# A ternary layer's weight sums made in the layer before it, and a mamba product made by VectorE from PSUM

## The diff under test

Layer A now carries the sums of |w| of layer B. Three SBUF buffers (ws, aliased with X2 and CE, which are idle then) receive the pieces; the loads stand in the sync queue between A's weight units, at u = 42 to 49 of a tile and at even u from 2 to 16 of the next, and wait for ScalarE's sum of the piece three before. ScalarE makes the sums with an Abs activation and its accumulated output: eight after each tile's norm, eight in the next tile's convolution, sixteen after the last tile.

exp(L) is written back into its PSUM bank; VectorE, no longer POOL, multiplies it by C into one of eight CE buffers, and the bank is free only after that. POOL keeps the decay of the state. In layer B, ScalarE makes Sign(w + thr) and VectorE combines it with the comparison w > thr by a minimum; POOL's comparison is gone, and there are six piece buffers instead of four. Layer D takes over the ring's semaphores.

```diff
+    U = Scope(nc, main, "pAw_")
+    X2 = U.sb("X2", [128, DI], BF16)
+    CE = [U.sb(f"CE{i}", [128, TILE], BF16) for i in range(8)]
+    U.close()
+    V = Scope(nc, main, "pAy_")
+    ws = [V.sb(f"ws{i}", [128, 1024], F32) for i in range(3)]
...
+    def load_piece(e, i, k):
+
+        if k % 16 == 0 or k == 48:
+            e.wait_ge(S["p_y"], 32 * (i + 1))
+            e.wait_ge(S["p_sU"], 4 * (i + 1))
+        if k >= 3:
+            e.wait_ge(S["a_ws"], k - 2)
+        e.dma_start(ws[k % 3][:], G["B_piece"](k)).then_inc(S["d_s%d" % (k % 3)], 16)
...
+                if i > 0 and u in range(2, 18, 2):
+                    load_piece(e, i - 1, 16 * (i - 1) + 8 + (u - 2) // 2)
+                if u >= 42:
+                    for k in ([16 * i + u - 42] if i + 1 < ntiles else [48 + 2 * (u - 42), 49 + 2 * (u - 42)]):
+                        load_piece(e, i, k)
...
+    def sum_piece(e, k):
+        e.wait_ge(S["d_s%d" % (k % 3)], 16 * (k // 3 + 1))
+        e.activation(ws[k % 3][:], ws[k % 3][:], AF.Abs,
+                     accum_out=G["acc"][:, k:k + 1]).then_inc(S["a_ws"], 1)
...
-        if n >= 2:
-            e.wait_ge(S["g_CE"], n - 1)
-        e.activation(eb[n % 2][:], expb[nth_eL(p) % 2][:, 0:TILE], AF.Exp, scale=-1.0).then_inc(S["a_E"], 1)
+        b = expb[nth_eL(p) % 2]
+        e.activation(b[:, 0:TILE], b[:, 0:TILE], AF.Exp, scale=-1.0).then_inc(S["a_E"], 1)
...
+                if i > 0 and c % 2 == 1:
+                    sum_piece(e, 16 * (i - 1) + 8 + c // 2)
...
+            for k in range(16 * i, 16 * i + (8 if i + 1 < ntiles else 16)):
+                sum_piece(e, k)
...
+    def old_share(e, i, p):
+
+        n = 16 * i + p
+        if p == 0:
+            e.wait_ge(S["a_pj"], 18 * i + 2)
+        e.wait_ge(S["a_E"], 48 * i + nth_eL(p) + 1)
+        if n >= 8:
+            e.wait_ge(S["p_y"], 2 * n - 14)
+        e.tensor_tensor(CE[n % 8][:].rearrange("p (j t) -> p j t", j=4),
+                        expb[nth_eL(p) % 2][:, 0:TILE].rearrange("p (j t) -> p j t", j=4),
+                        bcast(C2[:, (p // 4) * 128:(p // 4 + 1) * 128], [128, 4, 128], 1),
+                        ALU.mult).then_inc(S["v_CE"], 1)
...
+            for p in range(4):
+                old_share(e, i, p)
             e.wait_ge(S["p_ms"], 2 * i + 2)
             for m in range(32):
...
+                if m >= 2 and m % 2 == 0 and m // 2 + 3 < 16:
+                    old_share(e, i, m // 2 + 3)
...
     def exp_free(e, i, s):
+
         if s >= 2:
-            e.wait_ge(S["a_E"], 48 * i + s - 1)
+            p = [p for p in range(16) if nth_eL(p) == s - 2]
+            if p:
+                e.wait_ge(S["v_CE"], 16 * i + p[0] + 1)
+            else:
+                e.wait_ge(S["a_E"], 48 * i + s - 1)
...
-    def by_pool(m):
-
-        return m % 4 != 3
+    def signs(e, m):
+
+        e.wait_ge(S["d_s%d" % (m % NW)], 16 * (m // NW + 1))
+        if m >= 3:
+            e.wait_ge(S["v_tn"], m - 2)
+        e.activation(wsg[m % 3][:], ws[m % NW][:], AF.Sign, bias=thr[:, m // 32:m // 32 + 1]).then_inc(S["a_sg"], 1)
...
         for m in range(64):
-            if m >= 4:
-                e.wait_ge(S["v_rd"], m - 3)
-            e.dma_start(ws[m % 4][:], piece(m)).then_inc(S["d_s%d" % (m % 4)], 16)
-        for m in range(64):
-            if m < 4:
-                e.wait_ge(S["v_rd"], 61 + m)
-            else:
-                e.wait_ge(S["v_tn"], m - 3)
-            e.dma_start(ws[m % 4][:], piece(m)).then_inc(S["d_s%d" % (m % 4)], 16)
-            if m >= 5 and m % 2 == 1:
-                store_unit(e, (m - 5) // 2)
-        store_unit(e, 30)
-        store_unit(e, 31)
+            if m >= NW:
+                e.wait_ge(S["v_tn"], m - NW + 1)
+            e.dma_start(ws[m % NW][:], piece(m)).then_inc(S["d_s%d" % (m % NW)], 16)
+            if m >= 7 and m % 2 == 1:
+                store_unit(e, (m - 7) // 2)
+        for n in range(29, 32):
+            store_unit(e, n)
...
+            for fc in range(NFC):
+                if i == 0:
+                    signs(e, fc + 8)
...
-            e.scalar_tensor_tensor(ring[n % NS][:, (m % 2) * 1024:(m % 2 + 1) * 1024], ws[m % 4][:], thr[:, w:w + 1],
-                                   lt[:], ALU.is_gt, ALU.subtract).then_inc(S["v_tn"], 1)
+            e.scalar_tensor_tensor(ring[n % NS][:, (m % 2) * 1024:(m % 2 + 1) * 1024], ws[m % NW][:], thr[:, w:w + 1],
+                                   wsg[m % 3][:], ALU.is_gt, ALU.min).then_inc(S["v_tn"], 1)
```

More of the change, by code:

```diff
@@ L97, in phase_A @@
     Xd = [P.sb(f"Xd{i}", [128, 16 * 192], BF16) for i in range(2)]
-    X2 = P.sb("X2", [128, DI], BF16)
-    eb = [P.sb(f"eb{i}", [128, TILE], F32) for i in range(2)]
-    CE = [P.sb(f"CE{i}", [128, TILE], BF16) for i in range(4)]
     Rh = P.sb("Rh", [72, NH * 128], BF16)
@@ L154, in phase_A @@
                "p_pj a_pj a_cx v_cv a_cv a_dt v_dt p_ms v_ms a_bt p_gt a_gt p_hT v_X v_X2 p_sU v_st a_sb g_dec "
-               "p_E a_E v_M p_y a_y g_CE v_yg p_w p_o v_o")
+               "d_s0 d_s1 d_s2 a_ws p_E a_E v_M p_y a_y v_CE v_yg p_w p_o v_o")
     G["ring"] = [S["d_w%d" % k] for k in range(NS)], 16 * NU * ntiles // NS
+    def load_piece(e, i, k):
[5 more added lines that the diff above has]
+        e.dma_start(ws[k % 3][:], G["B_piece"](k)).then_inc(S["d_s%d" % (k % 3)], 16)
     def x_tile(i, c):
@@ L317, in act @@
             if i > 0:
-                e.wait_ge(S["g_CE"], 16 * i)
+                e.wait_ge(S["v_CE"], 16 * i)
             e.activation(C2[:], bank[1][:, 0:TILE], AF.Copy).then_inc(S["a_pj"], 1)
@@ L468, in x_decayed @@
             e.wait_ge(S["p_sU"], n)
+        if n > 0 and q == 0 and hh == 0:
+            e.wait_ge(S["a_ws"], 16 * i)
         ed = msb[:, 128 + q * 32 + 16 * hh:128 + q * 32 + 16 * hh + 16].rearrange("p (j f) -> p j f", f=2)
@@ L573, in pool @@
                 e.dma_start(wt[34:50], W[34:50]).then_inc(S["d_c5"], 16)
[L574 to L577, removed]
+            for q in range(NQ):
                 n = 4 * i + q
[L579 to L588, removed]
-                if m >= 4:
[L590 to L594, removed]
+                e.wait_ge(S["v_ms"], 2 * i + 1)
+                if n >= 1:
+                    e.wait_ge(S["v_st"], 2 * n)
+                    e.wait_ge(S["a_sb"], 2 * n)
+                sv = state[:].rearrange("p (j c) -> p j c", j=16)
+                e.tensor_tensor(sv, sv, bcast(msb[:, 256 + 16 * q:272 + 16 * q], [128, 16, 64], 2),
+                                ALU.mult).then_inc(S["g_dec"], 1)
     def norm_pe(e, i, j):
@@ L714, in pe @@
                 e.wait_ge(S["v_M"], 32 * i + m + 1)
-                e.wait_ge(S["g_CE"], 16 * i + m // 2 + 1)
+                e.wait_ge(S["v_CE"], 16 * i + m // 2 + 1)
                 if m % 2 == 0 and m >= 4:
@@ L727, in pe @@
                     op = e.matmul(dst, stateb[n % 2][:, j * 128:(j + 1) * 128],
-                                  CE[(16 * i + m // 2) % 4][:, (j % 4) * 128:(j % 4 + 1) * 128],
+                                  CE[(16 * i + m // 2) % 8][:, (j % 4) * 128:(j % 4 + 1) * 128],
                                   start=False, stop=True)
@@ L771, in pe @@
                     op.then_inc(S["p_w" if half == 0 else "p_o"], 1)
+    V.close()
     P.close()
-    return dict(sp=sp, act=act, dve=dve, pool=pool, pe=pe, end=[(S["v_o"], 8 * ntiles)])
+    return dict(sp=sp, act=act, dve=dve, pool=pool, pe=pe, end=[(S["v_o"], 8 * ntiles), (S["a_ws"], 64)])
 def norm_tensors(P, G):
@@ L852, in phase_B @@
     NS = 8
+    NW = 6
     P = Scope(nc, main, "pB_")
     xr = G["xr"]
-    W = nc.dram_tensor("B_W", [32, 128, 2048], F32, kind="ExternalInput").ap()
     b1T = nc.dram_tensor("B_b1T", [128, NFC], F32, kind="ExternalInput").ap()
@@ L864, in phase_B @@
     ring = [P.sb(f"ring{i}", [128, 2048], BF16) for i in range(NS)]
[L865 to L868, removed]
+    ws = [P.sb(f"ws{i}", [128, 1024], F32) for i in range(NW)]
+    wsg = [P.sb(f"wsg{i}", [128, 1024], BF16) for i in range(3)]
     tot = P.sb("tot", [128, 2], F32)
     thr = P.sb("thr", [128, 2], F32)
-    nthr = P.sb("nthr", [128, 2], F32)
     onesf = P.sb("onesf", [128, 128], F32)
@@ L877, in phase_B @@
     L["stat"] = [P.ps(f"stat{i}", [128, 512], F32) for i in range(2)]
-    S = P.sems("d_ini d_s0 d_s1 d_s2 d_s3 d_t0 d_t1 d_t2 d_t3 d_t4 d_t5 d_t6 d_t7 "
-               "v_ini v_rd v_sc p_sc g_lt v_lt v_tn a_xq p_st a_m2 v_var a_rs v_xn p_h a_h p_w p_o v_o")
+    S = P.sems("d_ini d_s0 d_s1 d_s2 d_s3 d_s4 d_s5 d_t0 d_t1 d_t2 d_t3 d_t4 d_t5 d_t6 d_t7 "
+               "v_ini v_sc p_sc a_sg v_tn a_xq p_st a_m2 v_var a_rs v_xn p_h a_h p_w p_o v_o")
     d_w, w0 = G["ring"]
-    def piece(m):
-        return W[m // 2][:, (m % 2) * 1024:(m % 2 + 1) * 1024]
+    piece = G["B_piece"]
     def unit_used(n):
@@ L948, in act @@
         e.wait_ge(S["d_ini"], 32)
+        e.wait_ge(S["v_sc"], 3)
+        for m in range(8):
+            signs(e, m)
         for i in range(ntiles):
             for fc in range(NFC):
```

(31 more changed lines are left out.)

## The program it belongs to

```python
# A: mamba, in its recurrent form (the kernel uses chunks of 128 steps)
A_bar = exp(A * dt)
Bu = B * (dt * x)
states = associative_scan(lambda l, r: (l_a * r_a, r_a * l_b + r_b), (A_bar, Bu))
y = einsum('bthpn,bthn->bthp', states, C) * silu(gate)
x = x + y @ w_out
# B: ternary
def _ternary(w):
    scale = maximum(mean(abs(w)), 1e-08)
    return clip(round(w / scale), -1.0, 1.0)
h = gelu(einsum('bsd,fd->bsf', ln(x), _ternary(W1)) + b1)
x = x + einsum('bsf,df->bsd', h, _ternary(W2)) + b2
```

## The kernel as it stood

| | |
|---|---|
| time, median of 3 | 2533.69 us (2532.94 to 2536.31) |
| profiled execution | 2542.24 us, span of its slowest core 2540.6 us |
| mamba layer | up to about 862 us of the span |
| first tile of the ternary layer | about 862 to 1232 us |
| PE, DVE, ACT, POOL busy | 1987.2, 1098.4, 845.7, 381.8 us |
| HBM read, written | 349.61 MB, 67.63 MB |

### Profiler output for the unedited kernel

One profiled execution on the slowest core, in us unless ns is written; L12 is line 12 of the kernel. 1 busy time (PEld: TensorE's weight loads), 2 busy tenths in 40 slices (PEclk: granted clock), 3 DMA queues, 4 the chain that ended last, 5 costly groups with the idle time before them and its releaser, 6 DMA issues.

```text
span 2540.6 us, 29802 instructions; the slowest of 8 cores (2513.2 to 2540.6 us)
## 1 busy us (share of the span) xinstructions
PE 1987.2 (78%) x9354; PEld 885.9 (35%) x9354; DVE 1098.4 (43%) x1555; ACT 845.7 (33%) x1379; POOL 381.8 (15%) x249
## 2 busy tenths in 40 slices
PE   3458968977968600774899998688888699999999
PEld 1123334434424200231344443233333244444444
DVE  6625675565575366556220201444555423131311
ACT  3426456466465100310314031343434331303110
POOL 5012412412412001676000000000000000000000
PEclk8768987977988855887999999799999799999999
DMA  9970430430420596998857673466400144545454
GB/s 141 133 138 25 130 88 17 134 92 9 134 67 18 163 284 189 259 256 232 185 174 160 193 188 114 112 116 91 92 1 1 42 150 149 182 150 181 151 177 147
DMA packets 105606, 334.38 MB, mean 132 GB/s; under 512 B 12680, under 2 KB 12976, under 8 KB 102320
## 3 DMA queue, kind: packets, MB, share of 16 engines
q1 hardware_dynamic: 96096, 289.80, 37.1%
q0 software_dynamic: 8736, 42.61, 12.8%
q10 hardware_dynamic: 624, 0.06, 0.0%
HBM read 349.61 MB, written 67.63 MB: 164 GB/s over the span
## 4 chain that ended last, share of the span: by engine, by line
PE 55%; DVE 13%; DMA 12%; issue 7%; ACT 7%; POOL 3%; another core or an unknown queue 1%; SPq 1%; DVEq 0%; ACTq 0%; POOLq 0%
PE pD_pkm L1601 13%; DMA pB_ws<-B_W 7%; PE pB_pkm L1065 7%; PE pD_pkm L1615 7%; PE pB_pkm L1050 6%; PE pAp_bank L606 4%; PE pC_bank L1413 3%; DVE pA_cvt L445 3%; PE pC_bank L1435 2%; PE pAp_bank L769 2%; PE pC_bank L1465 2%; POOL pB_wlt L973 2%; DMA A_wt_scr<-A_W 2%; PE pAp_bank L618 1%
## 5 line engine op out<-in xcount | busy, mean ns | idle before, releaser
L606 PE MATMUL pAp_bank<-pA_xn,pA_ring 128*128 128x512 bf16 x1088 | 273.9, 410 | 102.7 <-DMA pA_ring<-A_wt_scr 59.7
L1601 PE MATMUL pD_pkm<-pD_xn,pD_wu 128*128 128x512 bf16 x1536 | 334.2, 381 | 14.6 <-DVE pD_xn L838 14.6
L1065 PE MATMUL pB_pkm<-pB_hb,pB_ring 128*128 128x512 bf16 x1024 | 235.5, 394 | 56.8 <-DVE xr L1025 35.4
L1050 PE MATMUL pB_pkm<-pB_xn,pB_ring 128*128 128x512 bf16 x1024 | 236.3, 394 | 45.7 <-DVE pB_ring L1015 45.7
L1601 PEld LDWEIGHTS pD_pkm<-pD_xn,pD_wu 128*128 128x128 bf16 x1536 | 150.7, 98 | 198.0 <-issue 18.2
L606 PEld LDWEIGHTS pAp_bank<-pA_xn,pA_ring 128*128 128x128 bf16 x1088 | 109.6, 103 | 258.6 <-issue 155.7
L1577 DVE TENSOR_TENSOR pD_hb<-pD_gs,pD_pkm 128x512 bf16<-128x512 bf16 x96 | 66.0, 687 | 268.8 <-PE pD_pkm L1601 258.9
L973 POOL TENSOR_SCALAR pB_wlt<-pB_ws,pB_nthr 128x1024 bf16<-128x1024 f32 x48 | 138.1, 2891 | 253.0 <-DVE pB_thr L996 198.1
L1065 PEld LDWEIGHTS pB_pkm<-pB_hb,pB_ring 128*128 128x128 bf16 x1024 | 102.6, 101 | 189.2 <-issue 77.7
L1615 PE MATMUL pD_pkm<-pD_hb,pD_wd 128*128 128x512 bf16 x768 | 166.4, 379 | 0.0
L1050 PEld LDWEIGHTS pB_pkm<-pB_xn,pB_ring 128*128 128x128 bf16 x1024 | 102.7, 101 | 178.5 <-issue 67.8
(11 more groups left out here) (194 smaller groups left out, 2705.2 us busy)
## 6 DMA issues: line engine op xcount, KB each, us to landing
pB_ws<-B_W SPq DMA_DIRECT2D x128, 512.0 KB, 6.3
pA_ring<-A_wt_scr SPq DMA_DIRECT2D x200, 256.0 KB, 2.7
pB_ring<-B_wt_scr SPq DMA_DIRECT2D x96, 512.0 KB, 4.1
pD_wu<-D_wgu_scr SPq DMA_DIRECT2D x96, 512.0 KB, 4.1
pD_wd<-D_wd_scr SPq DMA_DIRECT2D x32, 768.0 KB, 5.2
B_wt_scr<-pB_ring SPq DMA_DIRECT2D x32, 512.0 KB, 7.5
D_wgu_scr<-D_wgu POOLq DMA_DIRECT2D x4, 3072.0 KB, 27.1
C_W_scr<-C_W POOLq DMA_DIRECT2D x5, 2048.0 KB, 24.3
```

The lines of the kernel that those rows point to most:

```text
L606: op = e.matmul(dst[:, 0:TILE], ring[n % NS][:, k * 128:(k + 1) * 128], xn[:, k * TILE:(k + 1) * TILE], start=(k == 0), stop=(k == KC - 1))
L1050: op = e.matmul(pkm[(40 * i + fc) % 6][:, 0:TILE], ring[n % NS][:, (fc % 2) * 1024 + k * 128:(fc % 2) * 1024 + (k + 1) * 128], xn[i % 2][: ...
L1065: op = e.matmul(pkm[(40 * i + 32 + dm) % 6][:, 0:TILE], ring[n % NS][:, f * 128:(f + 1) * 128], hb[:, fc * TILE:(fc + 1) * TILE], start=(f ...
L1601: op = e.matmul(bank(m)[:, 0:TILE], wu[n % NU][:, half * 1024 + k * 128:half * 1024 + (k + 1) * 128], xn[i % 2][:, k * TILE:(k + 1) * TILE ...
```

## Measured

The edit saved 3.6% of the run time.

The changed kernel took 2441.53 us, the median of four runs (2440.54 to 2444.11), against 2534.07 us of the kernel before, also four runs (2532.94 to 2536.31): a ratio of 0.9635, with a 95% interval of 0.9619 to 0.9652, or 92.5 us faster. Its profiled execution took 2440.54 us with a span of 2438.9 us on its slowest core, again core 6. The two profiled spans differ by 101.7 us, more than the medians, because the profiled execution of before lay 8 us above its median.

What follows compares the result with a forecast made beforehand. The prediction took the ternary layer's sums and rounding to be bound by DMA. Its sum was 2534 - 140 (ternary layer) + 65 (mamba layer) = 2459, rounded to 2458 us, range 2400 to 2500.

Steps and rivals of the forecast that it cites:

- The removed stretch: Ternary layer, 64 sum pieces at 276 GB/s: this stretch disappears, about 115 us; 27 us of norm and thresholds stay.
- The rounding: Ternary layer's rounding stage: keeps its bytes but runs at 276 GB/s instead of 237, 196 us from 228; 25 us off.
- The combination on VectorE: Ternary layer's rounding: POOL's slow comparison goes, so VectorE loses its partner at 1.75 us per piece.
- ScalarE's sums in the convolution: Mamba layer's convolution: eight sums per tile, about 1.07 us each against 0.9 us idle per chunk; roughly 10 us added.
- The sums between tiles: Mamba layer, between tiles, mostly behind the norm: the other sums add 3 us each time.
- The last sixteen pieces behind the last tile: End of mamba layer: sixteen pieces go through three buffers, the last weight units queue behind them; 15 us added.
- All the sums together: Mamba layer: the sums in the convolution, between tiles and after the last tile, forecast as 34 us added.
- The product of exp(L) and C on VectorE: Mamba layer: 64 products of 0.69 us move to VectorE from POOL's 1.16 us; 35 us added.
- the longer hold of the PSUM bank in the inner loop: Mamba inner loop: bank held until the product is made, half of VectorE's 44 us lands on the chain; 22 us.
- the first four products of a tile: Mamba layer, each tile: these products delay the tile's first exponents by 3 us; 12 us in all.
- The strongest counter-case: Mamba inner loop: longer bank hold adds over 1.1 us to each of 128 steps, 145 us; 2545 us; chance slower 0.05.

## Afterwards

### Why the prediction was right, and where its sizes were off

The change makes the kernel 92.5 us faster (ratio 0.9635) because the first pass over the ternary weights, 64 loads of 512 KB for the sums of |w| that moved 276 GB/s with TensorE nearly idle, no longer has a stretch of its own: it now runs in the mamba layer, whose DMA queue and ScalarE had room. The first rounded piece came 141.3 us after the start of the ternary layer before and 28.0 us after it now. With the sums alone put back there it came after 124.3 us, and the kernel took 2512.65 us instead of 2441.53 us.

The forecast was 2458 us, a gain of 76 us: 140 us off in the ternary layer, 65 us added in the mamba layer. Direction and mechanism were right. The ternary layer's sum came out well, 133.6 us in the medians over the cores, though partly by luck; the mamba layer was priced too high, 65 against 33.5 us. Its terms, as they stood, even add to 69 us (10, three times 3, 15 and 35), which was given as 65.

- The removed stretch, said to be 115 us, with 27 us of norm and thresholds that stay: 113.3 us less to the first combination, over eight cores, and 28.0 us stay. Both numbers were right, the reading behind them was not quite. Before, on the slowest core, the last sum ended at 989 us, 12 us into the stretch that was taken for norm and thresholds:

```profile
989.33 0.22 DVE L990 TENSOR_REDUCE pB_tot<-pB_acc 128x2 f32<-128x64 f32 x1
```

  The sums took 127.6 us from 861.7 us on, and the first combination followed 17.8 us behind them, at 1007.1 us, because the first 10 us of the norm ran under the sums. Those 10 us now stand alone, and the two cancel: 127.6 less 10.2 is 117.4 us, what this core gained to its first combination.
- The rounding, said to gain 25 us at 276 GB/s, the rate of the old sums: it gained 20.3 us from first to last combination (26 us by the bounds of the forecast on the slowest core), by two larger terms that the sum did not hold apart. The ceiling was too low: once the pieces flow, the stage moves 316 to 325 GB/s. Against that, the early cast of the next layer's weights pulls it down to 197 GB/s for 34 us. With the old comparison and four buffers, the sums still in the mamba layer, the rounding took 185.3 us; with the new form and the cast held back to its end 146.7 us; with the cast early 166.2 us. The size was close by luck: 38.6 us won and 19.5 us lost. The Trainium skill, HBM Reference, section Specifications (TRN2), gives about 358 GB/s per core when both cores of a pair stream; the 325 GB/s seen here lie below it.
- The combination on VectorE, said to lose POOL's comparison as its partner at 1.75 us a piece: it fell from 1745 to 1283 ns. With POOL comparing beside it, it varied, and without it does not, as the minimum, median and maximum in these two rows show, first before, then changed:

```profile
L1015 DVE SCALAR_TENSOR_TENSOR pB_ring<-pB_ws,pB_thr,pB_wlt x48: 1283/1924/2076, 1007.1 to 1197.5; 128x1024 bf16<-128x1024 f32 x48
```

```profile
L1029 DVE SCALAR_TENSOR_TENSOR pB_ring<-pB_ws,pB_thr,pB_wsg x64: 1275/1284/1286, 930.5 to 1100.6; 128x1024 bf16<-128x1024 f32 x64
```

  The kernel before shows the cause within itself. POOL compares until 1074.17 us; the combinations that run meanwhile take 1.93 and 2.06 us, those behind it 1.29 and 1.28 us:

```profile
1065.69 8.48 POOL L973 TENSOR_SCALAR pB_wlt<-pB_ws,pB_nthr 128x1024 bf16<-128x1024 f32 x3 [3.84 <-DMA pB_ws<-B_W]
1068.78 1.93 DVE L1015 SCALAR_TENSOR_TENSOR pB_ring<-pB_ws,pB_thr,pB_wlt 128x1024 bf16<-128x1024 f32 x1 [3.35 <-PE pB_pkm L1050]
1071.46 2.06 DVE L1015 SCALAR_TENSOR_TENSOR pB_ring<-pB_ws,pB_thr,pB_wlt 128x1024 bf16<-128x1024 f32 x1 [0.76 <-POOL pB_wlt L973]
1074.41 1.29 DVE L1015 SCALAR_TENSOR_TENSOR pB_ring<-pB_ws,pB_thr,pB_wlt 128x1024 bf16<-128x1024 f32 x1 [0.89 <-POOL pB_wlt L973]
1076.47 1.28 DVE L1015 SCALAR_TENSOR_TENSOR pB_ring<-pB_ws,pB_thr,pB_wltd 128x1024 bf16<-128x1024 f32 x1
```

  The Trainium skill, SBUF — State Buffer, section SBUF: two separate sides, says that VectorE and GpSimd hold a shared pair of ports in turn, each for a whole instruction. The trace agrees that the two get in each other's way, but not on the whole instruction: the combination from 1068.78 to 1070.71 us ends inside one comparison of POOL, which runs from 1068.51 to 1071.35 us. It was made 0.65 us longer and did not wait for POOL's end. The profile's spans on POOL are rough, so this is no proof against the page.

- ScalarE's sums in the convolution, said to cost 10 us: the convolution of each of three tiles is 1.6 to 1.9 us longer (46.8 to 47.1 us where it took 45.2), 5 us in all. Part of the time that the sums take ScalarE had spent waiting. ScalarE's rows around one sum (L264) of the changed kernel:

```profile
529.04 0.63 ACT L272 ACTIVATE pA_hb<-pA_cvt 128x512 bf16<-128x512 f32 x1 [0.93 <-DVE pA_halo L474]
529.57 1.04 ACT L264 ACTIVATE pAy_ws<-pAy_ws 128x1024 f32<-128x1024 f32 x1
530.52 0.19 ACT L264 ACTIVATION_READ_ACCUMULATOR pAy_ws<-pAy_ws 128x1 f32 x1
530.61 0.58 ACT L349 ACTIVATE pA_sbm<-pAp_bank 128x512 bf16<-128x512 f32 x1
```

  There is no table load around the sum. The Trainium skill, ScalarE: Activation LUTs, section Table sets, says that cheap functions such as abs lie in every set; the trace agrees: the mamba layer has 24 table loads before and after.

- The sums between tiles, said to cost 3 us each time: nothing that can be seen. From the last step of a tile's inner loop to the next convolution it is 66.4 to 68.5 us before and 66.3 to 68.7 us now.
- The last sixteen pieces behind the last tile, said to cost 15 us: 17.6 us. From the last step of the last inner loop to the ternary layer 47.2 us became 64.8 us, and with the sums back in the ternary layer it was 47.2 us again. ScalarE after the last gates (the first of the sums, then the ternary layer's first operation) and TensorE in the out projection:

```profile
862.66 1.06 ACT L264 ACTIVATE pAy_ws<-pAy_ws 128x1024 f32<-128x1024 f32 x1 [5.63 <-DMA pAy_ws<-B_W]
...
902.46 1.15 ACT L834 ACTIVATE pB_xq<-xr 128x512 bf16<-128x512 f32 x2 [2.38 <-DVE xr L430]
```

```profile
884.92 3.40 PE L809 MATMUL pAp_bank<-pA_hb,pA_ring 128*128 128x512 bf16 x8 [3.20 <-DMA pA_ring<-A_wt_scr]
```

  ScalarE waits for the next piece and TensorE for the weight units that stand behind the pieces in the same queue. All the sums together, forecast as 34 us of the mamba layer, cost it 20.1 us: it ended at 894.3 us with them and at 874.2 us without.

- The product of exp(L) and C on VectorE, forecast as 35 us: 22 us for the longer hold of the PSUM bank in the inner loop, and 12 us for the first four products of a tile. The second part was right: 2.7 us for each of four tiles, at times more. The first failed. The prediction put half of the 44 us of VectorE's new work on the chain of the loop; in the trace the work went into VectorE's own waits, which before the loop's multiplication Mb fell from 81.5 to 59.4 us, and the four loops of a core went only from 258.2 to 260.5 us. The whole term is 13 to 20 us. Without the sums in the mamba layer, the product on VectorE made that layer end at 874.2 instead of 860.8 us; with the sums there, the product put back on POOL made it end at 874.8 instead of 894.3 us, and the kernel took 2417.73 us. The two differ because with the product back on POOL the loops took 252.5 us in all, less than the 258.2 us before the change with the product on POOL too. They had a higher granted clock: seven of the 32 loops of all cores stood at 0.86 or more, and before the change none did. Why stays open.

The strongest counter-case, 1.1 us more for each of 128 steps and 2545 us, did not show: the loops grew by 2.3 us in all.

### What to carry to other kernels

A pass that only reads memory while TensorE waits is worth moving under a stage that leaves DMA idle; price it by the stretch in which its result is waited for, not by its busy time (here 113 us won, for 67 us of ScalarE's time elsewhere that made the other layer 20 us longer). What the engines do under that stretch comes out of hiding when it goes, here 10 us of a norm. When an engine is freed, look at what its queue issues next: here a bulk cast moved forward into the one stage that needed all the DMA, and took 19.5 us of the 38.6 us that the better rounding had won. Work put on an engine that waits in a loop can be free in the loop and still cost at the loop's entry, where nothing runs ahead yet.

### What the runs showed of the hardware that had not been expected

- The length of the mamba loop goes with its mean granted clock: at 0.87 of 2.4 GHz it took 59.4 us, at 0.71 65.5 us, with the same work and TensorE busy 43.2 and 51.7 us. Over the 32 loops of all cores of that run (the product back on POOL), those at 0.70 to 0.74 took 63.5 to 67.1 us, those at 0.86 to 0.92 57.2 to 61.4 us. Why tiles of one run were granted different clocks stays open.
- A casting DMA beside plain loads lowered what all 16 engines moved from 316 to 325 GB/s down to 197 GB/s, with a busy share of 0.99, and no piece was rounded for 21.2 us (11.3 to 21.2 us over the cores; 2.7 to 3.9 us with the cast held back). Part of the drop is the counting: the cast of the f32 tensor C_W is counted with its 2048 KB of bf16 output, and it reads twice that (the page's HBM reads, 349.61 MB, are more than all 334.37 MB that its DMA queues are said to move). Counted by what it reads, the 34 us would stand at about 260 GB/s, an estimate that takes the whole cast to lie in them. So a GB/s figure with a cast in it is not to be compared with one without.
- Of the last 30 us of the first ternary tile, behind the last rounded piece, 14 us belong to VectorE: it finishes the next tile's norm before it empties the six full PSUM banks (L1039), and TensorE does nothing. In the 16 us behind that TensorE is busy 15.1 us. In all TensorE waits 29.4 us, once, for L1039. The two stretches in the changed kernel, columns as in the tables of stretches above (us, then busy us of PE, PEld, DVE, ACT and POOL, clock, DMA share, GB/s):

```profile
1101.90:1115.90 14.00, 0.00 (x0) 0.00 (x0) 10.82 (x18) 2.63 (x3) 0.00 (x0) 0.50 0.52 189
1115.90:1132.00 16.10, 15.08 (x63) 6.59 (x64) 4.80 (x8) 0.00 (x0) 0.00 (x0) 0.87 0.30 99
```

  Before the change TensorE was idle in the same place for 14 us (1200.8 to 1215 us), and the change leaves it as it is.
